# An unrolled tokenizer with gates on alternating halves of the array, and first key tiles that are not cleared whole

**Profiler page.** How to read it: one execution, slowest core, us unless ns; L and a number is a source line. 1 busy time by engine, 2 the same in 40 slices (tenths; PEclk the granted TensorE clock), 3 DMA queues, 4 the chain that set the end, 5 groups by cost and what they waited for, 6 DMA issues and landing times. The chain is left out here.

```text
span 3116.9 us, 65187 instructions
## 1 busy us (share of the span) xinstructions
PE 2745.0 (88%) x20845; PEld 864.1 (28%) x20845; DVE 1133.9 (36%) x3715; ACT 2436.7 (78%) x3221; POOL 542.4 (17%) x584
## 2 busy tenths in 40 slices
PE   0398989579999999999999999999999999999774
PEld 0134433212222222222222222222222222222253
DVE  6344443202222223333333333333333333333377
ACT  0133233179999999999999999999998999999721
POOL 2200000000000011012222221112222222222253
PEclk9788688589999999999999999999999999999855
DMA  3323332220000123121222322122223222222243
GB/s 86 90 89 120 107 110 101 89 57 25 28 28 28 42 62 86 55 57 54 58 60 56 87 64 58 54 59 57 56 77 82 56 58 57 59 60 57 58 121 78
DMA packets 252001, 209.42 MB, mean 67 GB/s; under 512 B 137080, under 2 KB 245240, under 8 KB 251032
## 3 DMA queue, kind: packets, MB, share of 16 engines
q1 hardware_dynamic: 227176, 183.89, 20.9%
q0 software_dynamic: 15136, 12.91, 2.0%
q10 hardware_dynamic: 9360, 8.52, 1.0%
HBM read 113.07 MB, written 100.11 MB: 68 GB/s over the span
## 5 line engine op out<-in xcount | busy, mean ns | idle before, releaser
L1388 ACT ACTIVATE probs<-p_scores 128x896 f32<-128x896 f32 x2688 | 2216.7, 1009 | 85.4 <-PE p_scores L1241 78.2
L1259 PE MATMUL p_mixed<-probs,stage_v 128*9 128x448 f32 x10752 | 1271.4, 545 | 14.4 <-DVE mixed L1428 11.7
L1241 PE MATMUL p_scores<-stage_q,stage_k 64*128 64x448 bf16 x5376 | 813.3, 358 | 64.0 <-DMA stage_q<-q_rows 27.5
L1241 PEld LDWEIGHTS p_scores<-stage_q,stage_k 64*128 64x128 bf16 x5376 | 203.1, 93 | 1088.8 <-ACT probs L1388 971.0
L1101 POOL DMA_INDIRECT sorted_tokens<-x_token_major,sorted_rows x216 | 204.9, 949 | 1038.4 <-DVE sorted_rows L1566 980.8
L1605 DVE COPY tile_turned<-p_side 64x128 f32<-64x128 f32 x253 | 71.6, 283 | 674.7 <-PE p_side L1310 451.5
L1259 PEld LDWEIGHTS p_mixed<-probs,stage_v 128*9 128x9 f32 x10752 | 160.2, 88 | 349.3 <-issue 175.1
L639 ACT ACTIVATE gate_tanh<-p_s,tok_b_half 128x448 f32<-128x448 f32 x140 | 85.1, 633 | 156.2 <-PE p_s L538 150.7
L545 PE MATMUL p_h<-gated_taps,tok_w 128*64 128x448 f32 x280 | 161.6, 690 | 38.2 <-DVE gated_taps L702 38.2
L1428 DVE COPY mixed<-p_mixed 128x448 f32<-128x448 f32 x112 | 69.6, 622 | 307.1 <-PE p_mixed L1259 306.2
L538 PE MATMUL p_s<-hidden,tok_w 64*128 64x448 f32 x280 | 162.2, 689 | 1.4 <-ACT hidden L633 1.4
(11 more groups left out here) (264 smaller groups left out, 2289.5 us busy)
## 6 DMA issues: line engine op xcount, KB each, us to landing
tile_weights<-expert_weights SPq DMA_DIRECT2D x257, 128.0 KB
sorted_tokens<-zeros SPq DMA_DIRECT2D x28, 920.0 KB, 3.7
mixed_rows<-mixed SPq DMA_DIRECT2D x112, 224.0 KB, 2.3
stage_q<-q_rows SPq DMA_DIRECT2D x112, 112.0 KB, 2.2
tile_tokens<-sorted_tokens SPq DMA_DIRECT2D x322, 32.0 KB
sorted_tokens<-tile_outputs SPq DMA_DIRECT2D x322, 32.0 KB
q_rows<-qk_parts_chunk SPq DMA_DIRECT2D x168, 56.0 KB
k_rows<-qk_parts_chunk SPq DMA_DIRECT2D x168, 56.0 KB
```

Source lines behind the costliest of these rows:

```text
L1241: m = mm(p_sc[u % AHEAD][:, h, 0:CH], kst[p][at, u * P:u * P + P], qst[p][at, :], start=True, stop=True)
L1259: m = mm(p_mx[o32:o32 + HD + 1, 0:CH], vst[p][:, h, t, :], probs[:, t % RING, h, :], start=(r == 0), stop=(r == ROUNDS - 1))
L1388: a(probs[:, u % RING], p_sc[u % AHEAD][:, :, 0:CH], ACT.Exp).then_inc(e_rdy, 1)
```

**Starting point.**

| what | value |
|---|---|
| median of 3 runs | 3107.85 us (3099.09 to 3109.59) |
| profiled execution's own time | 3118.66 us |
| its span | 3116.9 us |
| mean granted TensorE clock | 0.922 |
| TensorE busy | 2745.0 us, 88% |
| ScalarE busy | 2436.7 us, 78% |
| VectorE busy | 1133.9 us, 36% |

**Task.**

```python
def _L0_tok_ref(x, W1, b1, W2, b2, W3, b3):
    t = _unfold3x3(x)                       # [B, 3136, 64*9]
    h1 = relu(einsum('bld,dc->blc', t, W1) + b1)
    s = sigmoid(einsum('blc,cd->bld', h1, W2) + b2)
    return einsum('bld,dc->blc', t * s, W3) + b3
...
h = _L0_tok_ref(x, ...)
h = _layernorm(h + _L0_attn_ref(h, ...))    # q, k, v of 8 heads of 8
h = _layernorm(h + _L0_ffn_ref(h, ...))     # top 2 of 16 experts
```

**Change tried.** All loops of the tokenizer are unrolled. `hidden` is held twice, in rows 0 to 63 and 64 to 127, and gates alternate between the halves, with four gate banks instead of two. Queries, keys and parts have two buffers by turns; the rows of a head are put in another order, so that one DMA stores all copies of a part: six DMAs per chunk for twelve. The h chunk is written once instead of twice. Token transposes and values share one bank and are made in every chunk. The next image comes in two pieces. In `fused_phase` only the parts of the key tiles that no load fills are cleared, and queries are loaded without waiting for keys; TensorE waits instead.

```diff
-Q_PARTS = (0, 0, 0, 1, 1, 2)
-K_PARTS = (0, 1, 2, 0, 1, 0)
+Q_SLOTS = (slice(0, 3), slice(3, 5), slice(5, 6))
+K_SLOTS = (slice(1, 6, 2), slice(0, 5, 4), slice(2, 3))
...
-        h1 = sb("hidden", [C, CH], F32)
+        h1 = sb("hidden", [P, CH], F32)
...
-        hT = sb("h_chunk", [P, CH], F32)
-        hTb = sb("h_image", [P, NP], F32)
-        part = sb("qk_parts_chunk", [P, 3, CH], BF16)
+        h_all = sb("h_image", [P, N], F32)
+        part = [sb(f"qk_parts_chunk{i}", [P, 3, CH], BF16) for i in range(2)]
...
+        BANKS = 4
-        p_s = [bank("p_s0"), bank("p_s1")]
+        p_s = [bank(f"p_s{i}") for i in range(BANKS)]
-        p_tm = bank("p_tm")
-        p_v = [bank("p_v0"), bank("p_v1")]
+        p_tv = bank("p_tokens_values")
...
+                        for a, at in enumerate(slots):
+                            copies = len(range(PRODUCTS)[at])
+                            sp.dma_start(rows[:, at, c * CH:c * CH + CH],
+                                         part[it % 2][i * C:i * C + C, a, :].unsqueeze(1).to_broadcast(
+                                             [C, copies, CH])).then_inc(stored[it % 2], 16)
...
+                    half = slice(0, C) if s % 2 == 0 else slice(C, P)
+                    if s < 2:
+                        pe.wait_ge(h1_rdy, 2 * it + 1 + s)
+                    if NSLOT * it + s >= BANKS:
+                        pe.wait_ge(th_rdy, NSLOT * it + s - BANKS + 1)
+                    mm(p_s[(NSLOT * it + s) % BANKS][:, 0:CH], k.w2[half, s, :], h1[half, :],
+                       start=True, stop=True).then_inc(s_sum, 1)
...
+                for it in range(TOTAL):
+                    if it >= 2:
+                        tokens_values(it - 2)
+                    for s in range(NSLOT):
+                        gate(it, s)
+                    if it:
+                        queries_keys(it - 1)
+                    for s in range(NSLOT):
+                        if it + 1 < TOTAL:
+                            hidden(it + 1, s)
+                        mix(it, s)
...
+                for it in range(TOTAL):
+                    take_hidden(it)
+                    if it:
+                        take_h(it - 1)
+                    for s in range(NSLOT):
+                        gate_tanh(it, s)
+                    if it:
+                        high_part(it - 1)
...
+                for it in range(TOTAL):
+                    if it + NCH < TOTAL:
+                        pad_piece(it)
+                    if it >= 2:
+                        take_tokens(it - 2)
+                    for s in range(NSLOT):
+                        gated(it, s)
+                    if it:
+                        middle_part(it - 1)
...
-                sp.wait_ge(k_clear, PAIRS)
                 for p in range(PAIRS):
                     load_keys(0, p)
-                for p in range(PAIRS):
-                    keys_there(0, p)
                     load_queries(0, p)
...
-                    v.memset(kst[p][:], 0.0).then_inc(k_clear, 1)
+                    v.memset(kst[p][0:HROWS, N:NP], 0.0).then_inc(k_clear, 1)
+                    v.memset(kst[p][HROWS:P, N - TAIL:N], 0.0).then_inc(k_clear, 1)
```

More of the change, by code:

```diff
@@ L37 @@
 HROWS = 64
-Q_PARTS = (0, 0, 0, 1, 1, 2)
-K_PARTS = (0, 1, 2, 0, 1, 0)
-BIAS_ROW = len(Q_PARTS) * HD
-SHIFT_ROW = BIAS_ROW + 3
+Q_SLOTS = (slice(0, 3), slice(3, 5), slice(5, 6))
+K_SLOTS = (slice(1, 6, 2), slice(0, 5, 4), slice(2, 3))
+PRODUCTS = 6
+SLOTS = HROWS // HD
+BIAS_SLOT, SHIFT_SLOT = PRODUCTS, PRODUCTS + 1
 PAIRS = H // 2
@@ L123, in __init__, with slots_of @@
         self.d_w = scratch("expert_weights", [EXP, P, 2 * C + FF], F32)
+def slots_of(d_rows):
+    return d_rows.rearrange("h (d s) n -> h d s n", s=SLOTS)
 def setup_phase(k):
@@ L205, in _ @@
                         load(w[C:P, s, :], by_tap[t])
-                load(w2raw[:], io["L0_tok_W2"])
                 for half in range(2):
+                    load(w2raw[half * C:half * C + C, :], io["L0_tok_W2"])
                     load(b2raw[half * C:half * C + C, :], io["L0_tok_b2"].rearrange("(c t) -> c t", t=K * K))
@@ L218, in _ @@
                 load(k.ident[:], io["c_ident"])
[L220 to L223, removed]
+                for d_rows, name, width in ((k.d_q, "c_q_rows", NP), (k.d_k, "c_k_rows", N)):
+                    sp.dma_start(slots_of(d_rows)[:, :, BIAS_SLOT:SLOTS, :].rearrange("h d s n -> h d (s n)"),
+                                 io[name].unsqueeze(0).to_broadcast([B * H, HD, 2 * width])).then_inc(written, 16)
+                sp.wait_ge(written, 32)
                 sp.wait_ge(rowed, 1)
                 for b in range(B):
-                    sp.dma_start(k.d_k[b * H:b * H + H, BIAS_ROW:SHIFT_ROW, :], rows[:, 0:N]).then_inc(written, 16)
+                    sp.dma_start(slots_of(k.d_k)[b * H:b * H + H, 0:3, BIAS_SLOT, :], rows[:, 0:N]).then_inc(written, 16)
                 sp.wait_ge(written, 16 * (2 + B))
@@ L388, in tok_phase @@
         lo_rdy = sem("lo_ready")
-        stored = sem("qk_stored")
-        tm_sum = sem("token_major_summed")
+        stored = [sem(f"qk_stored{i}") for i in range(2)]
+        tv_sum = sem("tokens_values_summed")
         tm_rdy = sem("token_major_ready")
-        v_sum = sem("values_summed")
         v_rdy = sem("values_ready")
@@ L407, in tok_phase @@
         fill_rows = k.d_x.rearrange("(p r) c -> p (r c)", p=P)
[L409 to L412, removed]
+        TOTAL = B * NCH
+        STORE = 16 * (len(Q_SLOTS) + len(K_SLOTS))
+        SPLIT_ROWS = 32
         def window(buf, c, tap):
             ki, kj = tap // K, tap % K
-            return buf[:, bass.ds(c * 8 + ki, 8), kj:kj + HW]
+            return buf[:, c * 8 + ki:c * 8 + ki + 8, kj:kj + HW]
         def slot_buf(b, s):
@@ L422, in shifted, with new_tiles, value_ops, chunk_stores @@
         def shifted(b, r, rows):
-            at = bass.ds(r + 1, rows)
+            at = slice(r + 1, r + 1 + rows)
             return ((pad_row[b % 2][0:C, at, 1:HW + 1], slice(0, C)),
-                    (pad_row[b % 2][C:P, bass.ds(r, rows), 1:HW + 1], slice(C, P)),
+                    (pad_row[b % 2][C:P, r:r + rows, 1:HW + 1], slice(C, P)),
                     (pad_col[b % 2][0:C, at, 1:HW + 1], slice(0, C)),
                     (pad_col[b % 2][C:P, at, 0:HW], slice(C, P)))
[L430 to L438, removed]
+        def new_tiles(c):
+            return range(c * CH // P, KT if c == NCH - 1 else (c + 1) * CH // P)
+        def value_ops(it):
+            return sum(3 if i % NCH == NCH - 1 else 1 for i in range(it + 1))
+        def chunk_stores(it):
+            return STORE * ((it + 2) // 2)
         image = raw[:].rearrange("p (r c) -> p r c", r=HW)
@@ L444, in _, with load @@
             def _(sp):
-                sp.sem_inc(stored, 1)
-                def load(b):
+                def load(b, first, last):
                     for half in range(2):
-                        sp.dma_start(raw[half * C:half * C + C, :],
-                                     io["x"][b].rearrange("c h w -> c (h w)")).then_inc(img_in, 16)
-                load(0)
+                        sp.dma_start(image[half * C:half * C + C, first:last, :],
+                                     io["x"][b][:, first:last, :]).then_inc(img_in[first > 0], 16)
+                load(0, 0, SPLIT_ROWS)
+                load(0, SPLIT_ROWS, HW)
                 sp.dma_start(head_sum[:], io["c_head_sum"]).then_inc(const_in, 16)
@@ L468, in _ @@
                 sp.wait_ge(pad_act, 2)
[L469 to L491, removed]
+                sp.wait_ge(pad_dve, 3)
+                load(1, 0, SPLIT_ROWS)
+                load(1, SPLIT_ROWS, HW)
+                def store(it):
+                    b, c = divmod(it, NCH)
+                    sp.dma_start(fill_rows[:, it * FILL:it * FILL + FILL], k.zero[:]).then_inc(filled, 16)
+                    sp.wait_ge(lo_rdy, it + 1)
+                    for i, (d_rows, slots) in enumerate(((k.d_q, Q_SLOTS), (k.d_k, K_SLOTS))):
+                        rows = d_rows[b * H:b * H + H].rearrange("h (d s) n -> (h d) s n", s=SLOTS)
+                        for a, at in enumerate(slots):
[3 more added lines that the diff above has]
+                                             [C, copies, CH])).then_inc(stored[it % 2], 16)
@@ L493, in _ @@
+                for it in range(TOTAL):
+                    store(it)
+                    b, c = divmod(it, NCH)
+                    if b + 2 < B and c in (SPLIT_ROWS // 8 - 1, NCH - 1):
+                        sp.wait_ge(pad_next, (it + 1) * 4)
+                        load(b + 2, *((0, SPLIT_ROWS) if c < NCH - 1 else (SPLIT_ROWS, HW)))
                 sp.wait_ge(bown, 1)
                 sp.dma_start(kmax[:], amax_b[C:P, :]).then_inc(kmv, 16)
-                sp.wait_ge(stored, STORE * B * NCH + 1)
+                for i in range(2):
+                    sp.wait_ge(stored[i], STORE * (TOTAL // 2))
@@ L500, in _, with low_part @@
             def _(pool):
```

(207 more changed lines are left out.)

88 lines of the change are left out of this document (15 added, 73 removed).

**After the run.** Change in run time: -8.1%.

The changed kernel takes 2854.99 us (median of 4, 2853.04 to 2855.15), the kernel before 3108.72 us (median of 4); the ratio is 0.9186 (95% interval 0.9164 to 0.9208).

A forecast was written before the change was run, and what follows sets the result against it. TensorE was taken to bound the tokenizer, both waiting for stores and running slowly (clock 0.79). Savings of 145 us there, 22 behind it and about 8 before first scores, a few back for unrolling: about 170 less, 2938 us, range 2890 to 3015.

The forecast's parts named there:

- the time of a chunk: Tokenizer: 11.1 us per chunk instead of 16.3 on average, 312 us in all, 145 less.
- The store loop goes out of the way: Tokenizer: two parts buffers and half as many store issues take out of the loop the storing each next split waits for.
- Half clock for a fifth of the stage: Tokenizer: TensorE assumed at half clock for a fifth of the stage, raising a chunk from 10.1 to 11.1 us.
- 10.1 us per chunk at full clock: Tokenizer TensorE work per chunk: nine matmul slots, 8.3 us, plus an estimated 1.8 us for transposes and values.
- The slot of 0.93 us: Tokenizer: one matmul slot, from successive gate matmuls starting 1.85 us apart with one hidden/mix pair between them.
- Pairs of gates: Tokenizer: gates alternating over the two row halves of the array count as three slots of 0.93 us instead of five.
- Behind the stage 22 us less: After the tokenizer: values, the last two store chains and the bound take 15 us instead of 37.
- First scores 8 us sooner: From the bound to first scores, 26.7 us before: about 8 less without four clears and the wait for all keys.
- Slower by TensorE at half clock throughout: Tokenizer rival: 28 chunks of 19 us, 75 us more, less 30 behind the stage, about 3153 us; slower given 0.03.

**Why the prediction was wrong: right in direction and cause, a chunk mis-sized.**

The main cause of the outcome is that a chunk of the tokenizer no longer waits for its store, so that TensorE works without pauses and at the full clock: the step from chunk to chunk is 7.97 us instead of 15.77. Before, a chunk's split had to wait until twelve DMAs had stored the only parts buffer of the chunk ahead of it. The gated taps stand behind that split, and TensorE paused for them (about 32 us in 12 waits from 145 to 545 us, the longest 3.50 us); behind some of these pauses its granted clock fell to half and stayed there for about 20 us, a mean of 0.79 over the stage. The change takes the store out of the loop, TensorE runs at 1.00 and is busy for 227.75 of 229 us, and what it has to do per chunk is less. Putting back the old storing alone (one buffer, twelve DMAs) cost 119 of the 254 us: step 11.92 us, clock 0.84. Six DMAs alone in the kernel before took 86 us off. No single part is the whole: gates without pairs cost 33 us, one buffer with six DMAs 26, two buffers with twelve DMAs 47; these overlap and do not add up.

The steps give an estimate of the shares, over the 27 steps of a run. The mean step is 15.77 us before and 13.07 with six DMAs alone; within an image of that kernel, where TensorE has no pauses and the clock is 1.00, it is 10.68; and it is 7.97 with the whole change. So about 73 us come from the shorter store loop, 65 from the image ends (value block, pause and half clock) and 73 from less TensorE work at the same clock.

The step of the prediction that failed is the time of a chunk: 11.1 us were forecast and 7.97 measured. Two of its terms were wrong, the share of half clock and the work at full clock.

- **The store loop goes out of the way: right.** The forecast named it as the cause of TensorE's waits. With the old storing put back alone the split waited for stores again and TensorE paused again (2.03 us in one chunk); in the changed kernel's stage neither is seen.
- **Half clock for a fifth of the stage: wrong.** The clock was 1.00 in all of it. The term was 1.0 us of the forecast's 11.1 us per chunk, 28 us in all. The fifth had no row behind it; the trace of before showed pauses ahead of the falls, and the change removed those pauses. Nor does a window of 15 busy us at 0.50 show that dense work cannot lift the clock: in the same spell, with TensorE busy for 5.00 of 5.00 us in each window, it is 0.51 from 445 to 450 us and 1.00 from 450. Why the kernel before had falls at an image's end, too, is seen in part where the six DMAs were put in alone: clock 1.00 within images, but 0.50 behind a pause of 1.38 us at each image's end. Leaving out most of the value block there did not keep the clock up. The changed kernel makes values two chunks late and has no such pause in its trace.
- **10.1 us per chunk at full clock: the term that was mis-sized most.** Measured at full clock: 2.84 us for gates, queries and keys (forecast 3.72), 3.91 for five hidden/mix pairs (4.65), 1.29 for transposes and values (1.8); 8.04 together, 2.1 us less, 60 us over 28 chunks. The slot of 0.93 us, the time of one matmul in the forecast, was read where each gate is followed by a hidden/mix pair. There, two slots took 1.85 us; four passes of 0.375 us in a row, as the changed kernel has them, would be 1.50. The difference is an estimated 0.17 us at each change of matmul shape, and the changed kernel has fewer changes because it puts gates together and pairs together; no run tested this order alone. And queries and keys lie on rows 64 to 127, so they run beside the last gate (in one chunk of the changed kernel their passes start at 324.55 and 324.93 us, the gate's last at 324.77), which the forecast counted as a slot of its own. The Trainium skill, "TensorEngine Tiling (Array Packing)", section "Key Properties", says that a change of tiling mode drains the array, while different tiles can work in parallel. The trace agrees with the second by these starts; the 0.17 us per change fit the first.
- **Pairs of gates: right in kind, too high in size.** The forecast saved two slots of 0.93 us, 1.9 us a chunk. With all gates on one half of the array the step was 1.24 us longer (9.21 against 7.97), 33 us in all, and 1.09 us without the one chunk in which the clock fell.
- **Behind the stage 22 us less: nearly right.** From the end of the last mix to the flag it was 40.52 us and is 14.05, 26 us less: no value block, and the split of the last chunk no longer waits for the stores of the one before.
- **First scores 8 us sooner: too little.** It was 17 us (26.75 to 9.67), in three parts. From the flag to the first key load it is 6.4 us less; four clears took 6.4 us, from 619.39 to 625.81. From there to the first load of queries it is 5.8 us less: that load was issued behind all twelve key loads, at 633.51, and now follows the first three, 1.8 us behind the first key load. And from that issue to the first scores it is 4.9 us less (9.78 to 4.90), as the queries no longer land behind all keys. The forecast put the clears and the wait for keys at 8 us together.
- **Slower by TensorE at half clock throughout: did not come.** No window of the stage showed less than full clock.
- **The range** reached down to 2890 us. Full clock alone would have given about 2910 by the forecast's own terms; the smaller chunk took it out of the range.

What is not settled: how much each of order, unrolling and value placing is worth on its own, and what lowers the clock. Pauses of 3.07 and 3.08 us in the kernel before left it at 1.00, one of 1.38 us at an image's end did not, and with all gates on one half of the array it fell once while TensorE had no pause at all.

**What to carry to other kernels.**

Where an engine is "busy" 90% of a stage at a low granted clock, look at what stands ahead of each fall of the clock. Here it was mostly a pause, and taking the pauses away paid twice, once for the pause and once for the half-speed work behind it; but some pauses had no fall behind them, and one fall had no pause ahead of it. When a new order of matmuls is priced, take the pitch from a stretch that already has that order; a pitch read between alternating shapes holds the price of the change of shape. A buffer that is stored by many DMAs costs their issue time in any loop that waits for it, and issue time of the queue even when two buffers take turns (47 us with twelve DMAs here).

**What the runs showed of the hardware.**

- Clock: in the kernel before it fell behind a pause of 3.50 us, and with six DMAs put in alone behind one of 1.38 us between transposes and values; it then stayed at 0.50 for 20 us and more while TensorE was busy without a gap. The Trainium skill, "TensorE: Matmul & The Clock Gate", section "Loop structure matters more than you think", says that matmuls kept back to back stay at the full clock and that a long DMA wait lets it fall. The changed kernel agrees, with 1.00 in a stage busy for 227.75 of 229 us; the kernel with all gates on one half of the array does not, with 0.89 from 250 to 280 us, busy for 30.00 of 30.00 us.
- One DMA that stores several copies of a part from a repeated source took about as long to issue as one that stores a single copy: three issues, of three, two and one copies, 1.92 us; six single ones 3.66 to 3.79 in the unrolled kernel.
- Twelve store issues took 9.52 us in the loop with addresses from registers and 7.49 us unrolled with constant ones, with the same bytes, in one chunk each; in the looped kernel's trace, register instructions stand between the issues.
